# A four-layer graph network on one core: norms side by side, a constant row for edgeless nodes, one batch ahead

## The chip, the cores and the metric

The kernel runs on one core of a Trainium2 chip. The metric is the time of one execution in microseconds (us), as the device measures it. Engines are named as in the profile: PE (TensorE), DVE (VectorE), ACT (ScalarE), POOL (GpSimd) and SP (SyncE, which here issues DMAs).

## The reference

The graph has N = 12,500 nodes and E = 400,000 edges, sorted by their target `dst`, with F = 64 features in fp32. Four layers follow one another, each with a residual and a layer norm over the 64 features:

```python
x = _layernorm(x + _L0_gnn_ref(x, edge_index, ...))                    # edge MLP, maximum over a node's edges
x = _layernorm(x + _L1_gnn_ref(x, edge_index, edge_attr_64, u, ...))   # node MLP
x = _layernorm(x + _L2_gnn_ref(x, src, dst, ...))                      # mean over edges, gate, linear
x = _layernorm(x + _L3_gnn_ref(x, node_type_4, edge_type_8, ...))      # typed attention

# L1: comb = [x, mean of edge_attr over the edges that leave the node, u]
out = relu(relu(comb @ W1 + b1) @ W2 + b2)
# L3: softmax over the edges of a target node, per head, then a linear of the node's type
alpha = exp(a - amax[dst]) / denom[dst]
h = segment_sum(m * alpha, dst);  return typed_linear(h, Wa, ntype)
# dst is drawn as 12500 * uniform ** 2, so low nodes have many edges; a node without edges gets 0 from L0 and L3
```

## The kernel before, in words

Nodes lie 128 to a tile: `NT` = 98 tiles, 98 x 128 = 12,544 rows, of which the last 44 are padding. `NB` = 7 tiles make a batch, `NBAT` = 14 batches. Edges lie in 128 x 5 chains that run through the sorted list in `T` = 125 steps.

In order of time the program has these stages. Phase a sorts edges by source (to about 4.7 ms). Phase b computes the edge MLP of layer 0 and, along each chain, a running maximum, which it stores for every edge in the table `run0` in HBM. At a node's last edge the running value is the node's result. The first node stage reads it there, finishes layer 0, and computes layer 1. Phase c (running sums over gathered rows, `run2`), the second node stage, phase d (running softmax state, `run3`) and the third stage follow.

`node_rows` on POOL opens each node stage. It gathers the first rows of the chains (`heads`), writes the joined ones back, and then fetches one row for each node with 98 indirect DMAs of 128 rows (L660), at the indices `end_x`, which DVE forms from the degrees once, ahead of phase b. A batch waits for its seven DMAs. An edgeless node has `end_x` of some other edge or 0, and its row is multiplied by `dmask`, which is 0 for such a node and 1 for the others.

First node stage. On DVE `gather1(b)` multiplies the rows by `dmask`, adds `x`, forms the layer norm (`norm`: sum, subtract mean, square, sum of squares, root, reciprocal, product) into the first half of `comb[b % 3]` (L1549 to L1525), and the means of the edge attributes, `side` times `cnt`, into its second half (L1554). PE transposes the seven tiles of `comb` (L893), ACT copies them out (`node_columns`, L767), PE multiplies by `W1` (L1052), ACT applies bias and relu (`hidden1`, L773), PE multiplies by `W2` (L1059), ACT applies the relu into `yb` (`update1`, L784). Then `update1(b)` on DVE adds the input of the layer (L1560) and forms the second layer norm into `x_sb` (L1525). The square root of each norm is ACT's (`root`, L762), with a wait on DVE ahead of the reciprocal (L1524). `stages` sets the order on DVE:

```python
def stages(first, second):
    first(0)
    first(1)
    for b in range(NBAT):
        if b + 2 < NBAT:
            first(b + 2)
        second(b)
```

All engines run their instructions in the order of the program; semaphores tie them together. On PE the order is hidden matmuls of b, transposes of b + 1, update matmuls of b. SP writes each finished batch to the table `tab_x2`, which phase c gathers from; L1572 is the first wide operation of DVE behind the stage.

Third stage. `gather3(b)` on DVE divides the accumulated values by the softmax sum: a reciprocal (L1710), its product with `dmask` (L1711) and a wide product into `ya` (L1712). PE transposes (L1136), ACT copies (`columns3`, L877), PE multiplies by the four types' weights (L1143). `update3(b)` selects by node type (L1719, two products of 1024 and 768 columns from PSUM), sums over types (L1727 to L1729) and forms the norm. `stages` gives the order here too.

Of the kernel before, what the change touches and what calls it, by code (L numbers as in the profile page):

```python
# [69 lines left out]
def gnn_program(nc, x, src, dst, attr, etype, ntype, w, out):  # L70
# [14 lines left out]
    def scratch(name, shape, dt=F32):  # L85
        return nc.dram_tensor(name, shape, dt, kind="Internal").ap()
# [5 lines left out]
    run0 = scratch("run0", (E, F))  # L92
    tab_x2 = scratch("tab_x2", (NP, F))
    run2 = scratch("run2", (E, F))
    tab_q = scratch("tab_q", (NP, F))
    tab_t = scratch("tab_t", (NP * ET, 2 * F))
    run3 = scratch("run3", (E, ROW3))
# [7 lines left out]
    with ExitStack() as ctx, ExitStack() as ctx_a, ExitStack() as ctx_e, ExitStack() as ctx_b, ExitStack() as ctx_p, ExitStack() as ctx_0, ExitStack() as ctx_1, ExitStack() as ctx_2:  # L105
        def sb(name, shape, dt=F32, stack=ctx):
            return stack.enter_context(nc.sbuf_tensor(name, shape, dt))

        def sem(name):
            return ctx.enter_context(nc.semaphore(name))  # L110
# [70 lines left out]
        hcol = sb("hcol", [P, P], F32, A)  # L181
        cntp = sb("cntp", [P, SUB, NT], F32, A)
# [82 lines left out]
        N1 = ctx_1  # L265
        comb = [sb(f"comb{i}", [P, NB, 2 * F], F32, N1) for i in range(3)]
# [29 lines left out]
        p_oh, p_mm, p_ac, p_zero = [sem("p_" + n) for n in ("onehot", "sums", "added", "zeroed")]  # L296
# [12 lines left out]
        prv = sem("before_in")  # L309
        n_r = [sem(f"n_rows{b}") for b in range(NBAT)]  # L310
# [13 lines left out]
        ZR = 10  # L324
# [27 lines left out]
        def columns_made(b):  # L352
            return 3 * b if b else 1
# [61 lines left out]
        def _(sp):  # L415
# [5 lines left out]
            with nc.allow_non_contiguous_dma("one index of each row of chains"):  # L421
                sp.dma_start(before_i[1:P, 0:1], dst.rearrange("(p i) -> p i", p=P)[0:P - 1, SUB * CL - 1:SUB * CL]
                             ).then_inc(prv, 16)
            sp.dma_start(x_sb[:, 0:NT - 1, :], node_tiles(x[0:N - LAST, :])).then_inc(x_in, 16)
# [51 lines left out]
            def edge_io(c, side_done, run_done, run_d, width, with_side):  # L476
# [5 lines left out]
                def store(t, tp):  # L482
                    sp.dma_start(chains(run_d)[:, :, bass.ds(t * (KS * width), KS * width)],
                                 run_view(tp, width).rearrange("p s k f -> p s (k f)")).then_inc(r_out[tp], 16)
# [79 lines left out]
        def _(pool):  # L564
# [51 lines left out]
            pool.wait_ge(a_done, 1)  # L616
            pool.wait_ge(e0_z, 16 * T)
# [65 lines left out]
        def _(act):  # L683
# [96 lines left out]
            def update1(b):  # L780
                act.wait_ge(n_m["1"], update_made(b))
                if b >= 3:
                    act.wait_ge(n_use["1"], b - 2)
                act.activation(yb[b % 3][:], bank[0][:, 0:NB * F].rearrange("p (c f) -> p c f", c=NB), ACT.Relu  # L784
                               ).then_inc(n_ev["1"], 1)

            root("1", 0, 0)
            columns1(0)
            hidden1(0)
            root("1", 1, 0)  # L790
            columns1(1)
            for b in range(NBAT):
                if b + 2 < NBAT:
                    root("1", 2 + 2 * b, 0)
                update1(b)
                root("1", 3 + 2 * b if b + 2 < NBAT else NBAT + b, 4)
                if b + 1 < NBAT:
                    hidden1(b + 1)
                if b + 2 < NBAT:
                    columns1(b + 2)  # L800
# [87 lines left out]
        def _(pe):  # L888
# [8 lines left out]
            pe.wait_ge(pre, 5)  # L897
# [146 lines left out]
            def columns1(b):  # L1044
                pe.wait_ge(n_v["1"], b + 1)
                transposes(pair[0], comb[b % 3], 2 * F).then_inc(n_m["1"], 1)
# [102 lines left out]
        def _(v):  # L1149
# [31 lines left out]
            v.wait_ge(pre, 5)  # L1181
# [154 lines left out]
            link(TS(W(2), W(2), -1.0, 0.0, ALU.add, ALU.max))  # L1336
            link(v.tensor_copy(end_x[:, 0:NT], W(2)))
            link(TS(W(3), deg[:], 0.0, SKIP, ALU.is_equal, ALU.mult))
            link(TT(start_x[:], W(1), W(3), ALU.add))
            link(TS(dmask[:], deg[:], 1.0, None, ALU.min))  # L1340
            link(TS(W(4), deg[:], 1.0, None, ALU.max))
# [189 lines left out]
            def stages(first, second):  # L1531
                first(0)
                first(1)
                for b in range(NBAT):
                    if b + 2 < NBAT:
                        first(b + 2)
                    second(b)

# [7 lines left out]
            def gather1(b):  # L1546
                y, both = ya[b % 3][:], comb[b % 3]
                r = rows_in(b, 0)
                link1(TT(y, r[:, :, 0:F], spread(cols(dmask, b), F), ALU.mult))  # L1549
                link1(TT(y, y, x_rows(b), ALU.add))  # L1550
                if b >= 3:
                    v.wait_ge(n_m["1"], columns_made(b - 3))
                link1(norm("1", link1, y, 0, root_of("1"), both[:, :, 0:F]))
                TT(both[:, :, F:2 * F], side[:, b * NB:(b + 1) * NB, :], spread(cols(cnt, b), F), ALU.mult  # L1554
                   ).then_inc(n_v["1"], 1)

            def update1(b):
                y = yb[b % 3][:]
                v.wait_ge(n_ev["1"], update_done(b))
                link1(TT(y, y, comb[b % 3][:, :, 0:F], ALU.add))  # L1560
                norm("1", link1, y, 4, root_of("1"), x_rows(b)).then_inc(n_use["1"], 1)
                v.wait_ge(n_use["1"], b + 1)
# [4 lines left out]
            link1(v.memset(hTn[F:F + 1, :, :], 1.0))  # L1567
            stages(gather1, update1)
# [135 lines left out]
            def gather3(b):  # L1704
# [6 lines left out]
                link3(TT(inv, inv, spread(cols(dmask, b), H), ALU.mult))  # L1711
# [22 lines left out]
            stages(gather3, update3)  # L1734
# [29 lines left out]
```

## Time and profile before

| | before |
|---|---|
| time, median of 3 runs | 19635.21 us (19606.31 to 19637.1) |
| profiled execution | 19425.3 us |
| its span | 19423.5 us |
| mean granted clock of PE | 0.525 |
| PE busy | 4712.7 us (24%) |
| DVE busy | 7110.8 us (37%) |
| ACT busy | 1013.1 us (5%) |
| POOL busy | 13120.1 us (68%) |

The span is what the profiler saw between the first and the last instruction of the profiled execution; that execution's own time is 1.8 us longer. Times of single instructions are counted from the span's start. A clock of 0.5 means that PE ran at 1.2 GHz, 1.0 that it ran at 2.4 GHz; values between are means over a stretch.

### The profile page before, as it was taken

Reading aid. Unit: us, or ns where it says so; the run is one execution under the profiler, and the core shown is the slowest. Engines: PE = TensorE matmul, PEld = TensorE weight load, DVE = VectorE, ACT = ScalarE, POOL = GpSimd, SP = SyncE. Lnnn points to the kernel's source line nnn. Section 1 sums busy time; section 2 is a strip of 40 time slices with the busy share of each in tenths; the row PEclk is TensorE's granted clock in tenths of the full one; section 3 lists DMA queues with packets and bytes.
Section 4 is the critical chain, followed back from the end, with each engine's and each line's share of the span. In section 5 each row is a group of like instructions: output and inputs, shape, how many; then the busy total and the mean of one; then the engine's idle time right before and its main releaser. Section 6 shows DMA issues by size and latency. Waiting matters only on the chain.

```text
span 19423.5 us, 125968 instructions
## 1 busy us (share of the span) xinstructions
PE 4712.7 (24%) x20806; PEld 3710.9 (19%) x20806; DVE 7110.8 (37%) x16320; ACT 1013.1 (5%) x4397; POOL 13120.1 (68%) x13050
## 2 busy tenths in 40 slices
PE   3221221221666666666510000000032000000002
PEld 2100010000566665566410000000021000000001
DVE  5444444443333433333331111111123444444444
ACT  0000000000000000000000000000022000000000
POOL 4666666667666666666657777777755666666665
PEclk9655555555555555555555555555566555555555
DMA  2222222221333333333211121211123333333332
GB/s 71 76 70 68 69 69 67 66 70 51 93 93 91 91 92 93 92 93 93 71 41 45 47 47 47 47 47 47 45 84 121 97 97 97 95 95 97 97 95 55
DMA packets 1464730, 1467.46 MB, mean 76 GB/s; under 512 B 727134, under 2 KB 1226293, under 8 KB 1464536
## 3 DMA queue, kind: packets, MB, share of 16 engines
q1 hardware_dynamic: 1029704, 830.45, 14.2%
q0 software_dynamic: 416960, 533.81, 12.1%
q10 hardware_dynamic: 18000, 102.41, 1.3%
q8 instruction: 30, 0.49, 0.0%
q14 instruction: 36, 0.29, 0.0%
HBM read 863.04 MB, written 602.69 MB: 75 GB/s over the span
## 4 chain that ended last, share of the span: by engine, by line
issue 31%; another core or an unknown queue 19%; DVE 18%; POOL 17%; PE 10%; DVEq 2%; DMA 2%; ACT 1%; SPq 0%; POOLq 0%; ACTq 0%
POOL gat L643 16%; PE pair L1011 4%; DVE oh_lo L1294 2%; DVE prod L1306 2%; DVE oh_hi L1296 2%; PE bank L1000 2%; DVE cur L1391 1%; DVE run_sb L1661 1%; DMA gat<-tab_t,gi 1%; DVE ar L1684 1%; DVE ag_idx L1310 1%; PE bank L1002 1%; PE bank L988 1%; DVE run_sb L1693 1%
## 5 line engine op out<-in xcount | busy, mean ns | idle before, releaser
L600 POOL DMA_INDIRECT perm<-at,ag_idx x3125 | 3135.3, 1003 | 1575.6 <-issue 937.5
L643 POOL DMA_INDIRECT gat<-tab_b,gi x3125 | 3121.2, 999 | 1588.0 <-issue 968.1
L643 POOL DMA_INDIRECT gat<-tab_x,gi x3125 | 3307.4, 1058 | 1191.1 <-issue 1187.7
L643 POOL DMA_INDIRECT gat<-tab_t,gi x3125 | 3027.8, 969 | 1373.5 <-issue 902.5
L1032 PE MATMUL pair<-ident,tails 128*64 128x128 f32 (+1 forms) x20 | 4.9, 421 | 8795.8 <-DVE tails L1474 4423.6
L1011 PE MATMUL pair<-blk,ohb 128*128 128x65 f32 x7500 | 1765.3, 422 | 12.5 <-DVE ohb L1416 12.3
L1032 PEld LDWEIGHTS pair<-ident,tails 128*64 128x64 f32 (+1 forms) x20 | 3.1, 170 | 8797.5 <-DVE tails L1474 4424.4
L1584 DVE TENSOR_TENSOR run_sb<-p,gat 128x320 f32<-128x320 f32 x625 | 314.9, 504 | 3702.2 <-DMA gat<-tab_x,gi 3691.9
L1011 PEld LDWEIGHTS pair<-blk,ohb 128*128 128x128 f32 x7500 | 1645.8, 329 | 88.0 <-DVE ohb L1416 14.0
L961 PE MATMUL bank<-oh_s,lo_bf 128*128 128x490 bf16 x625 | 368.2, 589 | 3219.1 <-DVE prod L1306 2638.4
L1290 DVE TENSOR_TENSOR oh_s<-iota_bf,st_sh 128x490 bf16<-128x490 bf16 x625 | 417.6, 668 | 1760.3 <-remote 1431.9
L1677 DVE TENSOR_TENSOR pr<-gat,cur 128x320 f32<-128x320 f32 x625 | 308.5, 494 | 1590.4 <-DMA gat<-tab_t,gi 1111.5
L988 PE MATMUL bank<-ident,ub 128*128 128x128 f32 x1250 | 408.0, 430 | 1693.0 <-DVE ub L1449 979.5
L961 PEld LDWEIGHTS bank<-oh_s,lo_bf 128*128 128x128 bf16 x625 | 65.2, 104 | 3353.5 <-DVE prod L1306 2740.8
L1402 DVE TENSOR_TENSOR run_sb<-p,bank 128x320 f32<-128x320 f32 x625 | 302.3, 484 | 1055.8 <-remote 833.3
L1391 DVE COPY_PREDICATED cur<-pn,edge 128x320 f32<-128x320 int32 x1250 | 640.7, 513 | 112.5 <-issue 85.2
L1000 PE MATMUL bank<-w,hT 128*128 128x128 f32 x2500 | 662.8, 420 | 0.0
L1416 DVE SCALAR_TENSOR_TENSOR ohb<-iota_bf,lo_of,blk 128x640 f32<-128x640 bf16 x750 | 659.1, 879 | 4.9 <-issue 1.5
L1306 DVE TENSOR_TENSOR prod<-bank,oh_s 128x490 f32<-128x490 f32 x625 | 413.8, 662 | 569.2 <-remote 450.8
L1000 PEld LDWEIGHTS bank<-w,hT 128*128 128x128 f32 x2500 | 609.6, 334 | 23.6 <-issue 0.2
L1425 DVE TENSOR_TENSOR side<-side,pair 128x64 f32 x750 | 163.5, 218 | 1184.4 <-remote 698.0
L988 PEld LDWEIGHTS bank<-ident,ub 128*128 128x128 f32 x1250 | 201.7, 220 | 1769.0 <-issue 1768.8
(283 smaller groups left out, 9830.6 us busy)
## 6 DMA issues: line engine op xcount, KB each, us to landing
edge<-start_rows SPq DMA_DIRECT2D x250, 800.0 KB
run<-run_sb SPq DMA_DIRECT2D x250, 800.0 KB
blk<-perm SPq DMA_DIRECT2D x750, 165.0 KB
run<-run_sb SPq DMA_DIRECT2D x125, 900.0 KB
at<-in_edge_attr SPq DMA_DIRECT2D x625, 160.0 KB
start_rows<-zeros ACTq DMA_DIRECT2D x125, 800.0 KB
tab_t<-trow SPq DMA_DIRECT2D x98, 512.0 KB
perm<-at,ag_idx POOLq DMA_INDIRECT x3125
```

What stands on the lines that cost most here:

```text
L600: pool.indirect_dma_start(perm_d, rows(perm_d, ag_idx[tp][:, k, s:s + 1]), at[tp][:, s, k, :], None).then_inc(a_sc[tp], 16)
L643: pool.indirect_dma_start(gat[:, k, s, 0:width], None, table, rows(table, gi[tp][:, s, k:k + 1])).then_inc(g_in[k], 16)
L961: pe.matmul(acc, lo_bf[:], flat(oh_s[q][:]), start=False, stop=False, skip_group_check=True).then_inc(a_adv, 1)
L988: pe.transpose(bank[q][:, i * P:(i + 1) * P], ub[q][:, 2 * i:2 * i + 2, :].rearrange("p s f -> p (s f)"), ident[:])
L1000: pe.matmul(o[:, i * P:(i + 1) * P], hT[q][:, i, :], w2_0[:].rearrange("p a f -> p (a f)"), start=True, stop=True)
L1011: last = pe.matmul(pair[i % 2][:, 0:AGW], ohb[i % 2][:, s, :], blk[i][:, s, 0:AGW], start=(s == 0), stop=(s == SUB - 1))
L1290: TT(oh_s[q][:], spread_mid(iota_bf[:, 0:NT], SUB), spread(st_sh[tp][:, :, k], NT), ALU.is_equal).then_inc(a_oh, 1)
L1294: TT(oh_lo[q][:], spread_mid(iota_bf[:], SUB), spread(st_dl[tp][:, :, k], P), ALU.is_equal).then_inc(a_od, 1)
L1296: TT(oh_hi[q][:], spread_mid(iota_bf[:, 0:NT], SUB), spread(st_dh[tp][:, :, k], NT), ALU.is_equal).then_inc(a_od, 1)
L1306: TT(prod[q][:], bank[3][:, 0:SUB * NT].rearrange("p (s h) -> p s h", s=SUB), oh_s[q][:], ALU.mult).then_inc(a_prod, 1)
L1391: return v.copy_predicated(cur[:], spread(pn[tp][:, :, k].bitcast(I32), F), edge0[tp][:, :, k, :])
L1416: v.scalar_tensor_tensor(ohb[i % 2][:], spread_mid(iota_bf[:], SUB), lo_of[:, bass.ds(j, 1)], spread(blk[i][:, :, AGW], P), ALU.add, ALU.i ...
```

## The change

It has three parts.

1. First node stage. The layer norm of the layer's input for batch b + 2 (`open1`, `input1`) and the one of its result for batch b (`close1`, `output1`) lie side by side in one tile `yz` and are formed by the same operations, of 896 columns (`norms1`, `both1`). The first two inputs, the last one and the last three results are formed alone (`first1`, `second1`). ACT takes one root for both (`roots1`). The means of the edge attributes are formed once for all nodes, and ACT copies them into `comb` (`mean_columns`).
2. The tables `run0`, `run2` and `run3` get one row more, which SP fills from the tile `none` at the start of the program (zeros; for `run3` with ones for the softmax sums). The index of an edgeless node is E, that row. The products with `dmask` in `gather1` and `gather3` go.
3. The order in the third stage is `gather3(b + 1)`, `update3(b)`.

```diff
-    run0 = scratch("run0", (E, F))
+    run0 = scratch("run0", (E + 1, F))
     tab_x2 = scratch("tab_x2", (NP, F))
-    run2 = scratch("run2", (E, F))
+    run2 = scratch("run2", (E + 1, F))
     tab_q = scratch("tab_q", (NP, F))
     tab_t = scratch("tab_t", (NP * ET, 2 * F))
-    run3 = scratch("run3", (E, ROW3))
+    run3 = scratch("run3", (E + 1, ROW3))
...
+        none = sb("none", [1, 2, ROW3], F32, A)
...
+        yz = [sb(f"yz{i}", [P, 2, NB, F], F32, N1) for i in range(2)]
+        sq2 = sb("sq2", [P, 2, NB, F], F32, N1)
...
-        ZR = 10
+        ZR = 11
...
+            for run_d, which, width in ((run0, 0, F), (run2, 0, F), (run3, 1, ROW3)):
+                sp.dma_start(run_d[E:E + 1, :], none[:, which, 0:width]).then_inc(none_out, 16)
...
             pool.wait_ge(a_done, 1)
+            pool.wait_ge(none_out, 48)
             pool.wait_ge(e0_z, 16 * T)
             first_of_chains(tab_a, l_ao, 16)
...
             def update1(b):
                 act.wait_ge(n_m["1"], update_made(b))
+                if b >= 2:
+                    act.wait_ge(n_use["1"], b - 1)
+                act.activation(yz[b % 2][:, 1], bank[0][:, 0:NB * F].rearrange("p (c f) -> p c f", c=NB), ACT.Relu
+                               ).then_inc(n_ev["1"], 1)
+
+            def roots1(i, low, high):
+                act.wait_ge(n_s["1"], i + 1)
+                act.activation(sm[:, 4 + low:4 + high, :], sm[:, 2 + low:2 + high, :], ACT.Sqrt, bias=eps_c[:, 0:1],
+                               scale=1.0 / F).then_inc(n_rt["1"], 1)
+
+            def mean_columns(b):
                 if b >= 3:
-                    act.wait_ge(n_use["1"], b - 2)
-                act.activation(yb[b % 3][:], bank[0][:, 0:NB * F].rearrange("p (c f) -> p c f", c=NB), ACT.Relu
-                               ).then_inc(n_ev["1"], 1)
-
-            root("1", 0, 0)
+                    act.wait_ge(n_m["1"], columns_made(b - 3))
+                act.activation(comb[b % 3][:, :, F:2 * F], side[:, b * NB:(b + 1) * NB, :], ACT.Copy).then_inc(p_copy, 1)
+
+            act.wait_ge(p_mean, 1)
+            for b in range(3):
+                mean_columns(b)
+            roots1(0, 0, 1)
             columns1(0)
             hidden1(0)
-            root("1", 1, 0)
+            roots1(1, 0, 1)
             columns1(1)
-            for b in range(NBAT):
-                if b + 2 < NBAT:
-                    root("1", 2 + 2 * b, 0)
+            for b in range(NBAT - 3):
                 update1(b)
-                root("1", 3 + 2 * b if b + 2 < NBAT else NBAT + b, 4)
-                if b + 1 < NBAT:
-                    hidden1(b + 1)
-                if b + 2 < NBAT:
-                    columns1(b + 2)
+                roots1(b + 2, 0, 2)
+                hidden1(b + 1)
+                columns1(b + 2)
+                mean_columns(b + 3)
+            roots1(NBAT - 1, 0, 1)
+            update1(NBAT - 3)
+            hidden1(NBAT - 2)
+            columns1(NBAT - 1)
+            roots1(NBAT, 1, 2)
+            update1(NBAT - 2)
+            hidden1(NBAT - 1)
+            roots1(NBAT + 1, 1, 2)
+            update1(NBAT - 1)
+            roots1(NBAT + 2, 1, 2)
...
             def columns1(b):
                 pe.wait_ge(n_v["1"], b + 1)
+                pe.wait_ge(p_copy, b + 1)
                 transposes(pair[0], comb[b % 3], 2 * F).then_inc(n_m["1"], 1)
...
+            v.memset(none[:], 0.0).then_inc(pre, 1)
+            v.wait_ge(pre, 6)
+            v.memset(none[:, 1].rearrange("a (h d) -> a h d", h=H)[:, :, HD], 1.0).then_inc(zeroed, 1)
...
-            link(TS(W(2), W(2), -1.0, 0.0, ALU.add, ALU.max))
-            link(v.tensor_copy(end_x[:, 0:NT], W(2)))
             link(TS(W(3), deg[:], 0.0, SKIP, ALU.is_equal, ALU.mult))
             link(TT(start_x[:], W(1), W(3), ALU.add))
             link(TS(dmask[:], deg[:], 1.0, None, ALU.min))
+            link(TS(W(2), W(2), -1.0 - E, None, ALU.add))
+            link(TT(W(2), W(2), dmask[:], ALU.mult))
+            link(TS(end_x[:, 0:NT], W(2), float(E), None, ALU.add))
...
-            def stages(first, second):
-                first(0)
-                first(1)
-                for b in range(NBAT):
-                    if b + 2 < NBAT:
-                        first(b + 2)
-                    second(b)
-
             link1, link2, link3 = [Link(v, ch_n[c], 0) for c in "123"]
             roots = {c: 0 for c in "123"}
 
@@ -1543,29 +1566,70 @@
                 roots[c] += 1
                 return roots[c]
 
-            def gather1(b):
-                y, both = ya[b % 3][:], comb[b % 3]
+            def open1(b, slot):
                 r = rows_in(b, 0)
-                link1(TT(y, r[:, :, 0:F], spread(cols(dmask, b), F), ALU.mult))
-                link1(TT(y, y, x_rows(b), ALU.add))
+                return TT(yz[slot][:, 0], r[:, :, 0:F], x_rows(b), ALU.add)
+
+            def close1(b):
+                z = yz[b % 2][:, 1]
+                v.wait_ge(n_ev["1"], update_done(b))
+                return TT(z, z, comb[b % 3][:, :, 0:F], ALU.add)
+
+            def norms1(i, slot, low, high):
+
+                y = yz[slot][:, low:high]
+                s2 = sq2[:, low:high]
+                mean, var, std, scale = [sm[:, 2 * n + low:2 * n + high, :] for n in range(4)]
+                link1(v.tensor_reduce(mean, y, AX, ALU.add))
+                link1(TS(mean, mean, -1.0 / F, None, ALU.mult))
+                link1(TT(y, y, spread(mean, F), ALU.add))
+                link1(TT(s2, y, y, ALU.mult))
+                v.tensor_reduce(var, s2, AX, ALU.add).then_inc(n_s["1"], 1)
+                v.wait_ge(n_rt["1"], i + 1)
+                link1(v.reciprocal(scale, std))
+
+            def input1(b, slot):
                 if b >= 3:
                     v.wait_ge(n_m["1"], columns_made(b - 3))
-                link1(norm("1", link1, y, 0, root_of("1"), both[:, :, 0:F]))
-                TT(both[:, :, F:2 * F], side[:, b * NB:(b + 1) * NB, :], spread(cols(cnt, b), F), ALU.mult
-                   ).then_inc(n_v["1"], 1)
-
-            def update1(b):
-                y = yb[b % 3][:]
-                v.wait_ge(n_ev["1"], update_done(b))
-                link1(TT(y, y, comb[b % 3][:, :, 0:F], ALU.add))
-                norm("1", link1, y, 4, root_of("1"), x_rows(b)).then_inc(n_use["1"], 1)
+                TT(comb[b % 3][:, :, 0:F], yz[slot][:, 0], spread(sm[:, 6, :], F), ALU.mult).then_inc(n_v["1"], 1)
+
+            def output1(b):
+                TT(x_rows(b), yz[b % 2][:, 1], spread(sm[:, 7, :], F), ALU.mult).then_inc(n_use["1"], 1)
+
+            def first1(b, i, slot):
+                link1(open1(b, slot))
+                norms1(i, slot, 0, 1)
+                input1(b, slot)
+                v.wait_ge(n_v["1"], b + 1)
+
+            def both1(b):
+                link1(open1(b + 2, b % 2))
+                link1(close1(b))
+                norms1(b + 2, b % 2, 0, 2)
+                input1(b + 2, b % 2)
+                output1(b)
+                v.wait_ge(n_v["1"], b + 3)
+                v.wait_ge(n_use["1"], b + 1)
+
+            def second1(b, i):
+                link1(close1(b))
+                norms1(i, b % 2, 1, 2)
+                output1(b)
                 v.wait_ge(n_use["1"], b + 1)
 
             klink(TS(cnt[:], cnt[:], 1.0, None, ALU.max))
             klink(v.reciprocal(cnt[:], cnt[:]))
             carry(0, F, 1, b_s)
-            link1(v.memset(hTn[F:F + 1, :, :], 1.0))
-            stages(gather1, update1)
+            link1(TT(side[:], side[:], spread(cnt[:], F), ALU.mult))
+            v.memset(hTn[F:F + 1, :, :], 1.0).then_inc(p_mean, 1)
+            v.wait_ge(p_mean, 1)
+            first1(0, 0, 0)
+            first1(1, 1, 1)
+            for b in range(NBAT - 3):
+                both1(b)
+            first1(NBAT - 1, NBAT - 1, (NBAT - 3) % 2)
+            for b in range(NBAT - 3, NBAT):
+                second1(b, b + 3)
 
 
             v.wait_ge(n_out["1"], 16 * NBAT)
@@ -1708,7 +1772,6 @@
                     v.wait_ge(n_v["3"], b - 2)
                     v.wait_ge(n_m["3"], (b - 3) * 2 + 1)
                 link3(v.reciprocal(inv, a[:, :, :, HD]))
-                link3(TT(inv, inv, spread(cols(dmask, b), H), ALU.mult))
                 TT(ya[b % 3][:].rearrange("p c (h d) -> p c h d", h=H), a[:, :, :, 0:HD], spread(inv, HD), ALU.mult
                    ).then_inc(n_v["3"], 1)
 
@@ -1731,7 +1794,11 @@
                 v.wait_ge(n_use["3"], b + 1)
 
             carry(2, H * HR, 2, d_acc)
-            stages(gather3, update3)
+            gather3(0)
+            for b in range(NBAT):
+                if b + 1 < NBAT:
+                    gather3(b + 1)
+                update3(b)
```

## Rows read from the trace of the kernel before

**Rows 1.** The chain that ended last, by engine, over the whole span.

```profile
issue 31%; another core or an unknown queue 19%; DVE 18%; POOL 17%; PE 10%; DVEq 2%; DMA 2%; ACT 1%; SPq 0%; POOLq 0%; ACTq 0%
```

**Rows 2.** Busy time by stretch: length; PE, PEld, DVE, ACT, POOL; clock, DMA, GB/s.

```profile
9606.00:9720.00 114.00, 22.66 (x68) 13.81 (x68) 25.75 (x48) 7.06 (x16) 86.77 (x90) 0.51 0.15 28
9720.00:9857.00 137.00, 84.17 (x282) 53.46 (x282) 106.15 (x204) 35.38 (x86) 0.00 (x0) 0.61 0.09 21
19182.00:19296.00 114.00, 25.55 (x70) 17.72 (x70) 26.02 (x44) 4.67 (x9) 86.54 (x90) 0.50 0.20 33
19296.00:19424.00 128.00, 85.79 (x224) 60.00 (x224) 101.38 (x167) 14.14 (x34) 0.00 (x0) 0.50 0.10 22
```

**Rows 3.** Time order, ACT, first node stage: start, duration, operation, [idle before and releaser].

```profile
9658.57 0.54 ACT L784 ACTIVATE yb<-bank 128x448 f32<-128x448 f32 x1 [30.00 <-remote]
...
9671.17 1.15 ACT L773 ACTIVATE hTn<-pair,c 64x512 f32<-64x512 f32 x2 [8.23 <-remote]
...
9727.87 0.54 ACT L784 ACTIVATE yb<-bank 128x448 f32<-128x448 f32 x1 [37.33 <-remote]
```

**Rows 4.** Time order, PE, first node stage.

```profile
9621.27 1.73 PE L893 MATMUL pair<-ident,comb 128*128 128x128 f32 x7 [3.08 <-issue]
9622.79 3.08 PE L1059 MATMUL bank<-w,hTn 65*128 65x64 f32 x14
9625.80 3.25 PE L1052 MATMUL pair<-cT,w 128*64 128x512 f32 x4
...
9740.32 0.98 PE L893 MATMUL pair<-ident,comb 128*128 128x128 f32 x7
...
9848.49 2.42 PE L1059 MATMUL bank<-w,hTn 65*128 65x64 f32 x14 [2.39 <-ACT hTn L773]
```

**Rows 5.** Groups by line, first node stage: busy, mean ns of one | idle before.

```profile
L1521 DVE TENSOR_TENSOR sq<-yb 128x448 f32<-128x448 f32 x14 | 8.7, 625 | 0.5
```

**Rows 6.** Time order, DVE, second half and end of the first node stage.

```profile
9728.44 0.62 DVE L1560 TENSOR_TENSOR yb<-yb,comb 128x448 f32<-128x448 f32 x1 [36.29 <-ACT yb L784]
...
9851.59 0.62 DVE L1560 TENSOR_TENSOR yb<-yb,comb 128x448 f32<-128x448 f32 x1 [3.29 <-ACT yb L784]
...
9855.65 0.62 DVE L1525 TENSOR_TENSOR x_sb<-yb,sm 128x448 f32<-128x448 f32 x1
9858.98 6.69 DVE L1572 TENSOR_TENSOR x_sb<-x_sb,blin 128x6272 f32<-128x6272 f32 x1 [2.71 <-DMA tab_x<-x_sb]
```

**Rows 7.** Time order, third stage, all engines.

```profile
19291.51 2.21 DVE L1719 TENSOR_TENSOR sel<-pair,nmask 128x1024 f32<-128x1024 f32 x2 [35.88 <-remote]
...
19334.76 2.21 DVE L1719 TENSOR_TENSOR sel<-pair,nmask 128x1024 f32<-128x1024 f32 x2
19337.01 1.09 DVE L1727 TENSOR_TENSOR sel<-sel 128x896 f32<-128x896 f32 x1
19337.12 6.31 PE L1143 MATMUL pair<-w_a,cT 64*128 64x256 f32 x14 [1.94 <-DVE sel L1719]
19343.36 1.70 PE L1136 MATMUL bank<-ident,ya 128*64 128x128 f32 x7
19343.88 0.19 DVE L1711 TENSOR_TENSOR s<-s,dmask 128x28 f32<-128x28 f32 x1
19344.64 2.21 DVE L1719 TENSOR_TENSOR sel<-pair,nmask 128x1024 f32<-128x1024 f32 x2
19345.10 0.96 ACT L877 ACTIVATE cT<-bank 64x512 f32<-64x512 f32 x2 [2.51 <-PE bank L1136]
```

**Rows 8.** Time order, POOL, row gathers of the first and third stage, 98 each.

```profile
9718.96 0.94 POOL L660 DMA_INDIRECT r<-run,end_x  x1 [0.30 <-issue]
...
19203.41 1.44 POOL L660 DMA_INDIRECT r<-run,end_x  x1 [0.30 <-issue]
```

**Rows 9.** Time order, start of the program: SP's early loads, POOL's first scatter.

```profile
61.22 6.36 SPq L437 DMA_DIRECT2D at<-in_edge_attr  x10
...
128.81 1.45 POOL L600 DMA_INDIRECT perm<-at,ag_idx  x1 [123.44 <-DVE ag_idx L1310]
```

More of the change, by code:

```diff
@@ L295, in gnn_program @@
         p_ld = [sem(f"p_block{i}") for i in range(PER)]
-        p_oh, p_mm, p_ac, p_zero = [sem("p_" + n) for n in ("onehot", "sums", "added", "zeroed")]
+        p_oh, p_mm, p_ac, p_zero, p_mean, p_copy = [sem("p_" + n) for n in ("onehot", "sums", "added", "zeroed", "means", "mean_cols")]
         fr, fr_w, scat = sem("first_rows_in"), sem("first_rows_out"), sem("starts_scattered")
@@ L309, in gnn_program @@
         prv = sem("before_in")
+        none_out = sem("edgeless_rows_out")
         n_r = [sem(f"n_rows{b}") for b in range(NBAT)]
@@ L482, in store @@
                 def store(t, tp):
-                    sp.dma_start(chains(run_d)[:, :, bass.ds(t * (KS * width), KS * width)],
+                    sp.dma_start(chains(run_d[0:E, :])[:, :, bass.ds(t * (KS * width), KS * width)],
                                  run_view(tp, width).rearrange("p s k f -> p s (k f)")).then_inc(r_out[tp], 16)
@@ L896, in _ @@
             pe.wait_ge(cst_v, 3)
-            pe.wait_ge(pre, 5)
+            pe.wait_ge(pre, 6)
             def weights():
@@ L1180, in _ @@
             v.memset(before_i[:, 0:1], -1).then_inc(zeroed, 1)
-            v.wait_ge(pre, 5)
+            v.memset(none[:], 0.0).then_inc(pre, 1)
+            v.wait_ge(pre, 6)
+            v.memset(none[:, 1].rearrange("a (h d) -> a h d", h=H)[:, :, HD], 1.0).then_inc(zeroed, 1)
             link = Link(v, ch_pre, 0)
```

## The prediction

> **What bounds the kernel now.** I read the page's chain first, then the busy time by stage, then the time order of ACT, PE and DVE inside the two stages that the change touches. The chain [rows 1] has no single engine in front; almost all of it lies in the four edge loops, which the diff leaves alone. What it edits lies in two short stretches, the first node stage (9606 to 9857) and the third (19182 to the end), 251 and 242 us of 19,423.5.
>
> Each of the two falls into halves [rows 2]. In the first (9606 to 9720, 19182 to 19296) POOL issues 90 of its 98 row gathers without a pause and DVE is busy for 26 us of 114. In the second POOL issues nothing and DVE is busy for 106 of 137 us and 101 of 128. The reader should see in [rows 3] why the first halves idle: `update1(0)` on ACT waits only for PE's counter. PE's record has those matmuls through at 9622.79 + 3.08 = 9625.87 [rows 4], yet ACT starts at 9658.57, and four such waits of 8 to 37 us follow one another (three of them stand in the rows). POOL's last gather starts at 9718.96 [rows 8]; ACT gets the next count at 9727.87 and from then on the stage runs without such gaps. So in the first half PE's counts arrive late, whatever DVE does, and only `update1(0)` is done by 9728. In the second half DVE sets the pace: from the close of batch 1 (9728.44) to that of batch 13 (9851.59) twelve steps take 123.2 us [rows 6], while PE and ACT work one batch or more ahead.
>
> **The change part by part.** *Two norms in one.* A step of DVE has 14 wide operations of 448 columns now, at 0.625 us [rows 5] and some 0.03 of gap. Afterwards it has four of 448 (open, close, input, output) and four of 896 (two sums, subtract, square). A 896-column operation takes 1.09 us in the third stage [rows 7], not 1.25. The two small operations and the trip to ACT for the root come once, not twice. From the start of a close to the end of its output is 9851.59 to 9855.65 + 0.62, 4.68 us [rows 6]; with the four wide operations longer by 1.09 - 0.625 = 0.47 each it is 6.55 to the end of the input product, then output and open, 0.66 each: DVE alone would take 7.9 us a step.
>
> But the order of the program now puts PE between two steps. `input1(b+2)` stands behind `close1(b)`, and PE's `update1(b+1)` matmuls stand behind the transposes of `columns1(b+2)`, which wait for that input. Before, the gather of batch b+2 ran ahead of the update of b, so those transposes were done early. Now the wait in `close1(b+1)` ends with: transposes and update matmuls back to back, 9621.27 to 9625.87, 4.60 us [rows 4], 0.54 for ACT's relu, 0.03 to DVE [rows 3, 6], and 0.1 as an estimate for the other two hand-overs. ACT's hidden relu (1.15 us, [rows 3]) and DVE's output and open (1.3) hide beside the transposes. A step takes 6.55 + 0.1 + 4.60 + 0.57 = 11.8 us. That is longer than the old average of 123.2 / 12 = 10.3.
>
> Ten such steps are left at 9728.44 if the first half gets as far as now. Nine from close to close take 106.5; the tenth up to its input 6.55. Then the tail: update of 11 done after 4.7, hidden of 12 3.25 [rows 4], its relu 1.15, update 3.1, hidden of 13 3.25, relu 1.15, update 3.1, relu 0.6, and close to output 4.68: 25.0. Together 138.1, to 9866.5, against 9856.3 now: +10. The lower bound is PE at its upper clock level. The transposes fell to 0.98 where 6.4 us of matmuls stood right ahead of them, and the last update took 2.42 [rows 4]; the clock granted over that half is 0.61, between 1.2 and 2.4 GHz [rows 2]. With both short, a step is 10.6 and the half ends 2 us before now. I take the slow rows, because the transposes now come first after PE's pause.
>
> The first half stays as it is: +-0. POOL's 98 gathers are untouched, and the chain of counts is the same three for each batch. One step more or fewer by 9728 is worth 11.8, which is the bound on both sides.
>
> *Means once.* One product of 6272 columns (6.69 us for that size, [rows 6]) replaces 14 products in the steps; it runs while POOL writes the joined heads and fetches the first rows, before 9606. ACT copies the means instead (0.54 for 448 columns, [rows 3]) in its pause ahead of the relu. Without that cover each would add its 0.54 to a step, 6 in all.
>
> *The constant row.* N is 12,500 and the tables hold 98 x 128 = 12,544 rows, and by the way in which `dst` is drawn the thinnest nodes expect 16 edges: the masks, and now the extra row, serve the 44 padding rows. The gathers stay 98 of 128 rows. Of the new work, three small DMAs and one wait precede the loads on SP's queue. SP's last early load is issued at 61.22 + 6.36 and POOL's first scatter is at 128.81 [rows 9], so 61 us cover them; uncovered they would cost some 2 us, three issues of at most 0.64 (6.36 / 10). The one index operation more on DVE runs once, ahead of the edge loops, and is a fraction of a us. Zero for both.
>
> *Third stage.* The mask product goes, 0.19 + 0.03 a batch [rows 7]. Nine gathers lie in the half that DVE paces: -2.0. One batch ahead instead of two moves the transposes of b+1 right ahead of the select of b: 1.70 + 0.96 [rows 7] and three hand-overs put the 6.31 us of matmuls at 2.9 to 9.2 after the start of the select. DVE returns at 9.88 - 0.22 = 9.66, so PE stays hidden by 0.5. The last step, without a gather on DVE, waits some 0.2 for it: -1.8. The first half of this stage is +-0 again, one update or 9.7 either way.
>
> What speaks against wide operations: POOL's gather took 0.94 alone and 1.44 beside the 896-column product of [rows 7] and its neighbours [rows 8]. The Trainium skill, "GPSIMD Engine Reference", section "Key points", says that GpSimd shares its SBUF interfaces with VectorE and contends with VectorE instructions of two SBUF inputs. By it the one or two wide steps of the first half end the gathers up to 1 us later, and the sum would be +9 instead of +8; the trace agrees with the direction.
>
> Sum: +10 - 1.8 = +8 on the profiled execution's 19,425.3, so 19,433. That execution is 210 us under the median of the three runs shown (19,635.2). I carry the difference over: 19,643.
>
> **The rivals.** *PE at its upper level.* The trip between two steps takes 3.4 instead of 4.6: -2 - 1.8, 19,631. For it: transposes at 0.98 in several steps. Against: they came behind 6.4 us of matmuls, which is no longer their place.
>
> *Slower: the first halves complete fewer steps.* The place is the wait in ACT's relu and in the third stage's select, while POOL gathers. In the first stage the transposes of batch 2 were issued ahead of the first close and now stand behind it, so late counts that overlapped could follow one another. In the third stage the select of b+1 now waits for two late counts in a row, those of its transposes and of its products, where the first of them came a batch earlier. Each lost step costs 11.8 there and 9.7 in the third stage. Now one close is through by the gathers' end, and the third select started at 19291.51 [rows 7]. It decides when three of the four are lost: +8 + 31 = +39; all four give 19,684. Against: after the last gather at 9718.96 the counts were there within 9 us.
>
> *Faster: the counts come in time.* Then ten steps run from 9627 on, end of stage near 9627 + 118 + 25 + 7 = 9777, -79 us; both stages together up to -170: 19,465 to 19,556. Against: the gathers that stand beside the late counts are untouched. The Trainium skill, "Perfetto Trace Analysis", section "Tensor Engine Instruction (MATMUL, LD_WEIGHTS)", has the count pushed as soon as PSUM acknowledges the write, which alone would give this case; the trace disagrees by 33 us at `update1(0)`.
>
> *The constant row does nothing* beyond the padding rows. I hold this for certain, and it is in the sum.
>
> **How the numbers follow.** A difference under 0.2% (39 us) can't be told from none here. My forecast (+8) has 0.56; PE at its upper level 0.18; fewer steps 0.11, of which 0.08 beyond the bound; counts in time 0.06; 0.09 is for what I don't see, such as the shifted addresses of the tables behind the longer `run0` and `run2`: 0.04 faster, 0.01 same, 0.04 slower. Faster 0.10, same 0.56 + 0.18 + 0.03 + 0.01 = 0.78, slower 0.12. The range takes the low bounds (-2 - 2 - 11.8 - 9.7 = -26) and the high ones (+10 - 2 + 1 + 11.8 + 9.7 = +31) and 16 us on each side for the spread of the runs (19,606 to 19,637): 19,593 to 19,682. I go to 19,585 and 19,695, which takes in all but one of the lost steps and about half of what I don't see; some 0.15 stays outside.
>
> **What would show it.** Steps of 10.6 to 12 us between two closes once POOL is done, with DVE idle some 4 us ahead of the close, released by ACT's relu, and four DVE operations of about 1.09. Steps of 8 would refute the trip through PE. In the third stage steps of 9.66 and no wait ahead of the select. Four late counts or so in each first half. Wrong would make me: gaps in the first halves that shrink or grow by more than a step or two, or an edge loop whose length changes.

## The result, and the profile after

The changed kernel takes 19645.3 us, the median of 20 runs (19612.74 to 19674.42), where the kernel before took 19617.35 (20 runs, 19577.26 to 19655.92). The ratio is 1.0014, with a 95% interval of 1.0008 to 1.002: 28 us slower, between 16 and 39, under the 0.2% that the prediction took as its bound. The forecast was 19,643 us, of which +8 were the change.

The two profiled executions can't be subtracted as wholes. Their spans, 19671.5 and 19423.5 us, differ by 248 us, most of it in edge loops with the same code: the sort takes 4693.7 us here and 4587.4 there. The kernel before itself had medians of 19432.42 and 19598.39 us in two later comparisons, on two chips, so that much of this is not the change's. So I compare stage by stage, with POOL's gathers as marks. The first node stage, from the first gather of the heads to the first gather of the next loop, grew from 284.2 to 297.7 us; the third, from its first gather of the heads to the end, from 273.3 to 274.5. That is +14.7. In both traces one close of the first stage is through when the row gathers end, so like stands beside like.

The same four stretches as in [rows 2], in the changed kernel (columns as there):

```profile
9796.00:9910.00 114.00, 20.87 (x61) 12.46 (x61) 16.06 (x27) 7.15 (x15) 86.73 (x90) 0.51 0.16 28
9910.00:10057.00 147.00, 84.57 (x289) 57.03 (x289) 87.76 (x132) 39.88 (x87) 0.10 (x1) 0.56 0.09 21
19429.00:19543.00 114.00, 25.57 (x70) 17.68 (x70) 19.85 (x32) 4.67 (x9) 86.52 (x90) 0.50 0.20 33
19543.00:19671.00 128.00, 86.39 (x224) 59.96 (x224) 104.78 (x164) 14.14 (x34) 0.00 (x0) 0.50 0.10 22
```

The first half is as long as before, POOL just as dense. In the second half of the first stage DVE has 18 us less to do than in [rows 2], and yet from the last row gather to the end of the last output it takes 10054.15 - 9910.10 = 144.1 us instead of 136.4. The reason is in one step of it, in time order, first DVE, then PE, then ACT:

```profile
9929.76 0.62 DVE L1576 TENSOR_TENSOR yz<-yz,comb 128x448 f32<-128x448 f32 x1 [4.18 <-ACT yz L791]
9930.42 1.08 DVE L1583 TENSOR_REDUCE sm<-yz 128x14 f32<-128x896 f32 x1
...
9935.74 0.62 DVE L1594 TENSOR_TENSOR comb<-yz,sm 128x448 f32<-128x448 f32 x1
9936.28 0.62 DVE L1597 TENSOR_TENSOR x_sb<-yz,sm 128x448 f32<-128x448 f32 x1
9936.99 0.63 DVE L1571 TENSOR_TENSOR yz<-r,x_sb 128x448 f32<-128x448 f32 x1
9941.80 0.62 DVE L1576 TENSOR_TENSOR yz<-yz,comb 128x448 f32<-128x448 f32 x1 [4.18 <-ACT yz L791]
```

```profile
9936.51 1.73 PE L920 MATMUL pair<-ident,comb 128*128 128x128 f32 x7 [4.25 <-DVE comb L1594]
9938.02 3.09 PE L1087 MATMUL bank<-w,hTn 65*128 65x64 f32 x14
9941.04 3.25 PE L1080 MATMUL pair<-cT,w 128*64 128x512 f32 x4
```

```profile
9941.15 0.54 ACT L791 ACTIVATE yz<-bank 128x448 f32<-128x448 f32 x1 [1.44 <-PE bank L1087]
```

From close to close it is 9941.80 - 9929.76 = 12.04 us. The input is there at 9936.36; transposes and update matmuls follow one another from 9936.51 to 9941.11; ACT's relu lets the close start at 9941.80. DVE stands idle for 4.18 us in each step.

The first half shows the late counts again (a count is the semaphore step behind PE's matmuls, for which ACT waits), in ACT's time order (compare [rows 3]):

```profile
9847.75 0.54 ACT L791 ACTIVATE yz<-bank 128x448 f32<-128x448 f32 x1 [33.65 <-issue]
...
9860.38 1.15 ACT L780 ACTIVATE hTn<-pair,c 64x512 f32<-64x512 f32 x2 [6.31 <-remote]
...
9917.08 0.54 ACT L791 ACTIVATE yz<-bank 128x448 f32<-128x448 f32 x1 [37.06 <-remote]
```

Counted from the first row gather (9786.07 here, 9595.89 before), the last of these is at 131.0, against 132.0 before. The first half of the first stage gave and took nothing.

What the forecast did not have is ahead of that half. DVE, then POOL, at the heads:

```profile
9771.85 6.68 DVE L1623 TENSOR_TENSOR side<-side,cnt 128x6272 f32<-128x6272 f32 x1
```

```profile
9772.80 6.63 POOL L663 DMA_INDIRECT run<-heads,joined_x  x1 [2.95 <-DVE heads L1531]
9779.74 1.00 POOL L663 DMA_INDIRECT run<-heads,joined_x  x1 [0.30 <-issue]
```

POOL's first write of the joined heads starts beside DVE's product of the means and ends 0.9 us after it. Its neighbour takes 1.00. Those 5.6 us delay all 98 row gathers.

In the second half of the third stage a step is 9.65 us (9.88 before), and only the last select waits:

```profile
19640.78 2.21 DVE L1782 TENSOR_TENSOR sel<-pair,nmask 128x1024 f32<-128x1024 f32 x2
...
19650.43 2.21 DVE L1782 TENSOR_TENSOR sel<-pair,nmask 128x1024 f32<-128x1024 f32 x2
...
19659.83 2.22 DVE L1782 TENSOR_TENSOR sel<-pair,nmask 128x1024 f32<-128x1024 f32 x2 [0.69 <-PE pair L1171]
```

### The profile page after: what moved, and what is told of

It is laid out like the page before. It is cut to its first block, busy times and chain, and to the rows that moved or that the text cites. A ratio compares the mean times of both kernels' runs of the same rounds, so it can differ in the third digit from the quotient of the medians.

```text
span 19671.5 us, 125884 instructions
## 1 busy us (share of the span) xinstructions
PE 4715.3 (24%) x20806; PEld 3714.6 (19%) x20806; DVE 7094.8 (36%) x16216; ACT 1020.5 (5%) x4400; POOL 13135.7 (67%) x13050
## 4 chain that ended last, share of the span: by engine, by line
issue 31%; another core or an unknown queue 19%; POOL 19%; DVE 17%; PE 9%; DVEq 2%; DMA 2%; ACT 1%; SPq 1%; POOLq 0%; ACTq 0%
POOL gat L650 18%; PE pair L1038 3%; DVE oh_lo L1324 2%; DVE prod L1336 2%; DVE oh_hi L1326 2%; PE bank L1027 1%; DVE run_sb L1725 1%; DVE ag_idx L1340 1%; DVE ar L1748 1%; DVE cur L1422 1%; DMA gat<-tab_t,gi 1%; PE bank L1029 1%; PE bank L1015 1%; DVE run_sb L1757 1%
```

## The experiments

My theory: the first stage pays for PE's trip between two steps and for the means' product beside POOL, and both stages lose most of their first half because PE's counts come late while POOL issues gathers without a pause. Stage lengths below are read as above; the same code differs by up to 8 us from kernel to kernel (the third stage of the first two edits, 267.0 and 270.1, is that of the changed kernel, 274.5), for closes and selects get through beside the gathers earlier or later. Ratios are to runs of the kernel before on the same chip.

| kernel | ratio (95%) | first stage | third stage |
|---|---|---|---|
| before | 1 | 284.2 | 273.3 |
| changed | 1.0014 (1.0008 to 1.002) | 297.7 | 274.5 |
| input three ahead | 0.9984 (0.9975 to 0.9993) | 254.5 | 267.0 |
| means on ACT | 1.0004 (0.9995 to 1.0014) | 286.1 | 270.1 |
| wait for all rows | 1.0032 (1.0021 to 1.0042) | 319.8 | 295.8 |
| constant row alone, on before | 1.0002 (0.9993 to 1.0011) | 272.7 | 273.0 |
| three ahead, means on ACT | 0.9986 (0.9977 to 0.9995) | 251.5 | 274.4 |
| update matmuls twice | one run | 340.5 | 274.5 |
| rows with pauses | 0.9925 (0.991 to 0.994) | 210.4 | 192.6 |
| three ahead, means on ACT, pauses | 0.9922 (0.9907 to 0.9937) | 207.7 | 193.0 |
| pauses alone, on before | 0.9932 (0.9919 to 0.9946) | 203.2 | 203.0 |
| as two above, half the pauses | 0.9913 (0.9899 to 0.9926) | 185.2 | 185.1 |
| and third stage two ahead | 0.9942 (0.9926 to 0.9959) | 186.9 | 201.2 |

**Input three batches ahead.** `both1(b)` opens batch b + 3, a third `first1` goes ahead, and ACT's root moves behind the copies:

```diff
-                link1(open1(b + 2, b % 2))
+                link1(open1(b + 3, b % 2))
...
                 update1(b)
-                roots1(b + 2, 0, 2)
                 hidden1(b + 1)
                 columns1(b + 2)
+                roots1(b + 3, 0, 2)
                 mean_columns(b + 3)
```

> The changed kernel with the layer's input formed three batches ahead of the update instead of two (ACT's root moved behind the columns of the step). Theory, the trip through PE sets the step: transposes and update matmuls no longer stand between input and close, PE needs 1.73 + 3.09 + 3.25 = 8.07 us a step and DVE 7.9, so a step falls from 12.03 to 8.1 to 8.8, the first node stage ends some 33 us earlier than in the changed kernel, and the time is 0.998 to 0.999 of the kernel before. Rival, the wide operations or PE's low clock set it: the step stays at 11 or more and the stage moves by less than 10 us. In both the first half stays bound by PE's late counts, one close by the end of the row gathers.

The first stage fell by 43 us. In DVE's time order the close stands right behind the open, with no wait:

```profile
9773.59 0.63 DVE L1571 TENSOR_TENSOR yz<-r,x_sb 128x448 f32<-128x448 f32 x1
9774.25 0.62 DVE L1576 TENSOR_TENSOR yz<-yz,comb 128x448 f32<-128x448 f32 x1
```

The step is 7.89 us, what DVE's own operations take. From the third close to the twelfth it takes 70.3 us instead of 108.3, 38 less. Some 6 more come from a second close that got through beside the gathers in this trace, where the first update's count was 9.2 us behind PE's recorded end (9600.12 + 3.09 = 9603.21) instead of 31.8. PE's and ACT's time order at that update, ACT's first line released by the transposes:

```profile
9600.12 3.09 PE L1087 MATMUL bank<-w,hTn 65*128 65x64 f32 x14
```

```profile
9600.37 0.98 ACT L774 ACTIVATE cT<-pair 128x512 f32<-128x512 f32 x2 [2.81 <-PE pair L920]
...
9612.38 0.54 ACT L791 ACTIVATE yz<-bank 128x448 f32<-128x448 f32 x1 [6.59 <-remote]
```

In time the ratio fell from 1.0014 to 0.9984, clear of both intervals. The wide operations themselves cost nothing extra: the trip through PE was the price. ACT's root moved in the same edit, so the two were not tried apart.

**Means scaled by ACT.** DVE's product goes, and ACT's copy of a batch becomes seven, one for each tile, with `cnt` as their scale.

```diff
-            link1(TT(side[:], side[:], spread(cnt[:], F), ALU.mult))
...
-                act.activation(comb[b % 3][:, :, F:2 * F], side[:, b * NB:(b + 1) * NB, :], ACT.Copy).then_inc(p_copy, 1)
+                for i in range(NB):
+                    last = act.activation(comb[b % 3][:, i, F:2 * F], side[:, b * NB + i, :], ACT.Copy,
+                                          scale=cnt[:, b * NB + i:b * NB + i + 1])
+                last.then_inc(p_copy, 1)
```

> The changed kernel without DVE's product of 6272 columns: ACT scales the means when it copies them, seven small operations a batch. Theory, DVE's one long operation keeps POOL from issuing: the first write of the joined heads falls from 6.63 us to 1.0, the row gathers start 5.6 us earlier after the heads, and the first node stage is 5.6 us shorter; steps stay at 12.03 because ACT's copies (7 x 0.22 = 1.5 us as an estimate) lie in its idle 5.46 us. Rival, the long first write is a matter of its own DMA: it stays at 6 us and nothing moves.

POOL's time order:

```profile
9574.72 1.02 POOL L663 DMA_INDIRECT run<-heads,joined_x  x1 [2.87 <-DVE heads L1534]
9576.05 1.00 POOL L663 DMA_INDIRECT run<-heads,joined_x  x1 [0.31 <-issue]
```

The long first write is gone, and the row gathers start 17.7 us after the heads instead of 23.4. The stage is 11.6 shorter; the other 6 are again a second close that got through beside the gathers, which moves from trace to trace. In time, 1.0004 against 1.0014, the two intervals overlap.

**Wait for all rows.** DVE waits for the last rows ahead of `first1(0)` and of `gather3(0)`.

```diff
+            v.wait_ge(n_r[NBAT - 1], 16 * NB)
             first1(0, 0, 0)
...
+            v.wait_ge(n_r[NBAT - 1], 16 * NB * 3)
             gather3(0)
```

> The changed kernel with DVE waiting for all 98 row gathers before the first batch of the first node stage, and again of the third. Theory L, PE's counts come late while POOL gathers, in every execution: only one close and three selects are lost, the first stage ends some 22 us later, the third some 21, the time is 43 us above the changed kernel (ratio to before 1.0035), and in the trace no count is late. Rival P, the late counts belong to the profiled execution alone: without the profiler nine steps of 12.03 and ten of 9.65 would lie beside the gathers, and waiting costs some 200 us in time (ratio to before 1.011) while the trace shows only 43.

Throwing the overlap away costs 22.1 and 21.3 us in the trace, and 0.0018, 35 us, in time (2 to 66 by the ends of the two intervals). So the runs without a profiler lose their first halves too; a loss of 200 us is excluded. Beside no gathers the counts are on time: here ACT's first update follows the end of its matmuls (9758.81 + 3.08 = 9761.89) by 0.04 us.

```profile
9758.81 3.08 PE L1087 MATMUL bank<-w,hTn 65*128 65x64 f32 x14
```

```profile
9761.93 0.54 ACT L791 ACTIVATE yz<-bank 128x448 f32<-128x448 f32 x1 [1.90 <-PE bank L1087]
```

**The constant row alone**, put into the kernel before: the longer tables, the three DMAs, the index arithmetic, and no products with `dmask`.

> The kernel before with the constant row alone (longer tables, three small DMAs, index arithmetic, no products with dmask). Theory, it costs nothing and takes 0.66 us from a step of the first node stage and 0.22 from one of the third: steps 10.64 to 9.98 and 9.88 to 9.66, 9 us in all, time within 0.2% of before (ratio 0.9995). Rival, the longer tables shift the addresses of what lies behind them and the edge loops pay for it: ratio 1.0005 to 1.002, with a loop of gathers from a shifted table that is longer than before in the trace.

Steps are 9.98 us, as expected. In time it can't be told from no change. Longer tables may cost the edge loops something within the interval, -14 to +21 us, which their single traced executions can't show.

**Both edits together.**

> Both of the first two edits on the changed kernel: input three batches ahead, means scaled by ACT and not by DVE. If they add up, the first node stage is the 254.5 us of the three-ahead kernel (from the first gather of heads to the first gather of the next loop) less 5.6, some 249, and the ratio to before is 0.998. Rival: ACT's seven copies (1.5 us) now lie in a step of 7.9 us and stretch it, 10 steps by up to 1.5, so that the gain of 5.6 is used up.

251.5 us: the step stays 7.89 with ACT's copies in it, and the row gathers start 5.4 us earlier, but one close fewer got through beside them, which gave part of it back.

**Update matmuls twice.** Each of the seven tiles' update matmuls is issued a second time, with the same result.

```diff
-                for i in range(NB):
+                for i in list(range(NB)) * 2:
```

> The changed kernel with the 14 update matmuls of a batch of the first node stage issued twice (same result). Theory I, beside the gathers PE needs some 2.5 to 2.8 us for each matmul, whatever its record shows (34.6 and 38.5 us for the 14 update matmuls, 18.2 for the 7 transposes, 12.6 for the 4 hidden ones): the first close comes 70 us later than the second transposes' count instead of 35, at about 97 us after the first row gather, and the second close only after the gathers. Rival II, the count itself is held whatever stands ahead of it: the first close moves by 3 us only, to about 65. In both a step behind the gathers grows by 3.1 to 15.1 us.

PE's and ACT's time order at the first update:

```profile
9764.78 6.07 PE L1087 MATMUL bank<-w,hTn 65*128 65x64 f32 x28
```

```profile
9841.23 0.54 ACT L791 ACTIVATE yz<-bank 128x448 f32<-128x448 f32 x1 [75.23 <-remote]
```

The wait doubles with the matmuls. By its record PE is through with them at 9770.85; the count lets ACT go 76 us after that of the transposes ahead of them, 103.4 us after the first row gather (97 expected, 61.7 in the changed kernel). That is 2.7 us for each of 28 matmuls. A count held as such would have moved by 3. It is one trace, but 76 us lie far outside what the 14 matmuls took elsewhere (12.0 us with input three ahead, 34.6 in the changed kernel).

**Rows with pauses.** POOL waits after each batch of seven row gathers until they have landed.

```diff
                                             ).then_inc(n_r[t // NB], 16)
+                    if t % NB == NB - 1:
+                        pool.wait_ge(n_r[t // NB], 16 * NB * (n + 1))
```

> The changed kernel with POOL waiting, after each batch of seven row gathers, until its rows have landed (in all three node stages); gathers of a stage take some 14 x 1.8 = 25 us longer. Theory I, PE's counts are late because POOL issues without a pause, and a pause of some 2 us lets them through: steps of 12 us beside the gathers, some eight or nine more by their end in the first stage and in the third, ratio to before 0.993 to 0.997. Rival II, what holds the counts needs far longer to drain (in the changed kernel the last ones came 7 us after the last gather): nothing passes earlier and each stage is longer by some 25 us, ratio 1.003 to 1.006.

This is the largest effect of the study, from a wait that was added. POOL's and ACT's time order:

```profile
9726.10 1.28 POOL L667 DMA_INDIRECT r<-run,end_x  x1 [1.71 <-DMA r<-run,end_x]
```

```profile
9747.66 0.54 ACT L793 ACTIVATE yz<-bank 128x448 f32<-128x448 f32 x1 [1.90 <-PE bank L1089]
...
9759.88 0.54 ACT L793 ACTIVATE yz<-bank 128x448 f32<-128x448 f32 x1 [1.44 <-PE bank L1089]
...
9771.93 0.54 ACT L793 ACTIVATE yz<-bank 128x448 f32<-128x448 f32 x1 [1.44 <-PE bank L1089]
```

Pauses of 1.7 to 3.1 us stretch the row gathers from 124.0 to 161.8 us, and beside them steps of 12 us run through. Only 25.3 us are left behind the last gather, instead of 150.3; in the third stage 23.7 instead of 128.8. Expected was 0.993 to 0.997; it is 0.9925. The pause stands in the second node stage too, where it gains nothing: that stage takes 516.1 us, 517.2 without.

**Pauses on the other versions.**

> Input three batches ahead, means scaled by ACT, and POOL's pause after each batch of row gathers. Theory I: steps of 8 us can't run ahead of the rows, which arrive every 10.7 us, so the first stage ends some 30 us behind the last gather and the third some 35: ratio to before 0.990 to 0.995. Rival II: the pauses bring nothing, and the ratio is that of the unpaced one plus 0.003 to 0.004.

> The kernel before with nothing but POOL's pause after each batch of seven row gathers. Theory I, once the counts are in time the rows set the pace (a batch every 11 to 12 us), so that its steps of 10.64 us keep up as well as the changed kernel's of 12.03: first node stage 17.7 + 160 + 27 = 205 us, third 193, ratio 0.992, as of the changed kernel with the pause, and the change is worth nothing there. Rival: the late counts hang on something that the change brought into the steps (POOL and DVE side by side), and the kernel before gains clearly less, ratio 0.995 or more.

With pauses the rows set the pace, and a faster step is worth nothing: 207.7 and 193.0 us with input three ahead, 210.4 and 192.6 without. The kernel before, with nothing but the pause, has the same sum of both stages, 406.2 us against 403.0; its first stage is 7 us shorter than the changed kernel's, which has the long write beside the means' product, and its third 10 longer.

**Half the pauses**, after every 14 row gathers.

> Input three batches ahead, means scaled by ACT, and a pause only after every second batch, so 14 row gathers (17.5 us) between two pauses. In the unpaced kernels the counts were in time for the first 28 us of the gathers. Theory: then 17.5 us can't build up a delay that a pause of some 2 us doesn't clear, the gathers of a stage take some 14 us less than with every pause, and both stages end as much earlier: ratio 0.990 to 0.992. Rival: a delay builds up between the pauses, PE gets through only near a pause, and the ratio is 0.993 to 0.996.

```profile
9631.26 1.28 POOL L667 DMA_INDIRECT r<-run,end_x  x1 [1.64 <-DMA r<-run,end_x]
...
9651.01 1.28 POOL L667 DMA_INDIRECT r<-run,end_x  x1 [1.73 <-DMA r<-run,end_x]
```

Pauses of 1.7 us after every second batch are enough: the stages take 185.2 and 185.1 us. At 0.9913 this is the fastest version of the study, faster than both kernels; its interval overlaps those with all pauses.

**Third stage two ahead again**, on that version.

> The kernel with a pause after every 14 row gathers, with the third stage's old order (two batches ahead), its mask product left out as in the changed kernel. Theory, with counts in time the order decides how many updates are left when the last rows land: three with two ahead (batches 11 to 13), two with one ahead, so the third stage grows by one step, 9.7 us, from 185 to 195 us, all of it behind the last row gather (23.7 to some 33). Rival: the mask product and not the order made the third stage of the paced kernel before longer, and the stage stays at 185. The time can't tell 10 us from none well; the trace decides.

The stage is 16 us longer, all behind the last row gather (40.5 us for 23.7). The first select comes 29.7 us after the first row gather instead of 20.2, the one step of the theory; the other 7 us are a single gap, from the second select to the third, of 17.7 us where the steps around it take some 11. What made it was not tried. In time the version is at 0.9942 against 0.9913, more than 16 us would give (0.0008), and the two intervals touch. Once counts are in time the order matters, and by these traces one ahead is the better.

## Why the prediction was right, point by point

**The trip through PE** held: 12.04 us a step where 11.8 was forecast, DVE idle for 4.18 where "some 4", released by ACT's relu. From the close of batch 1 to the end of the last output it was 10054.15 - 9917.73 = 136.4 us, 138.1 in the forecast, 127.8 before: +8.6 for +10. PE at its upper level did not happen: in all ten steps the transposes took 1.73 us, and the granted clock of that half fell from 0.61 to 0.56. The step with input three ahead shows the other number of the forecast, DVE's own 7.9 us.

**The first half** of the first stage stayed as it was, for the reason given: POOL's gathers are untouched. Waiting for all rows, the doubled matmuls and the pauses show that reason, and that it isn't the profiler's. "The counts come in time" was set aside rightly for this change, and its price was of the right size: pauses took 169 us off the two stages (297.7 + 274.5 to 210.4 + 192.6) where I had worked out up to 170.

**Means once** was the term that failed. I cost the product of 6272 columns at zero because it runs while POOL writes the joined heads. That write was no cover but what it blocked: 6.63 us for 1.02, +5.6. I had weighed the same effect on the row gathers (0.94 to 1.44 us, at most 1 us in all) and had not put it to the longest operation of the change. The Trainium skill, "GPSIMD Engine Reference", section "Key points", says that GpSimd shares its SBUF interfaces with VectorE; this trace agrees, with 5.6 us for one product of two SBUF inputs.

**The constant row** is nothing in time, as forecast, and its saved products are worth the 0.66 and 0.23 us a step that they took.

**The third stage** has the steps forecast, 9.65 for 9.66. Its last select waits 0.69 us instead of 0.2, and the fourth select starts 20.9 us after the last row gather instead of 19.1. So it gained nothing, +1.2 for -1.8, within the scatter of that stage. The rival of fewer steps shows in this trace: the third select starts 127.4 us after the first row gather, behind the last gather, where before it started at 119.4, ahead of it. The next one makes up most of that. The order alone does not decide that, for with input three ahead and with the means on ACT, where the third stage is the same, three selects are ahead of it again.

**The sum.** +8 was forecast, 14.7 can be found in the two stages (+13.5 and +1.2), 28 was measured, from 16 up. Of the 20 us between forecast and measurement the product beside POOL accounts for 5.6. That the time itself was met within 3 us (19,643 for 19645.3) is luck: the median of three runs that the sum started from lay 18 us above that of twenty, and the change came out 20 us dearer. Where the rest lies stays open. The second node stage, with the same code, takes 517.2 us for 513.5, and 510.4 to 525.1 over the other traces. Addresses shifted by the longer tables are one candidate, and the constant row alone, at 1.0002, neither shows nor excludes it. The traces bound it no closer: the three edge loops behind the sort take 13,497.1 us in the kernel before and 13,520.3 in it with pauses, both with the old tables, and with the longer ones 13,517.2 (constant row alone) and 13,496.7 (input three ahead).

## What to carry to other kernels

An operation merged or moved for one engine changes what stands between two steps on the others: follow the new order to the next wait before the saved work is counted. An operation costed at nothing because it lies beside another engine's work has to be checked against what the two share. Where waits end at a time that no record explains, look at which engine is busy without a pause meanwhile; a short added wait there was worth more than five times what the change cost.

## What the runs showed of the hardware that was not expected

Beside POOL's indirect DMAs, issued every 1.25 us without a pause, PE's counts were in time up to the transposes of the second batch, 27 us after the first row gather. From then on they came late. How late the next one came differs from trace to trace: 31.8 us behind PE's recorded end in the changed kernel, 9.2 with input three ahead, 3.3 with the means on ACT. With the delay built up they came as if each matmul took 2.5 to 2.8 us: 34.6 and 38.5 us for 14 and 76.2 for 28, while PE's records show 3.1, 3.3 and 6.1 us. A pause of 1.7 us after 14 gathers was enough to keep nearly all of them in time. Whether PE itself is slow there or only its counts are, and whether POOL's issuing does it or its DMAs in flight (the pause stops both), the runs don't tell. The Trainium skill, "Perfetto Trace Analysis", section "Tensor Engine Instruction (MATMUL, LD_WEIGHTS)", has the semaphore updated once PSUM acknowledges the write; beside idle POOL the trace agrees (0.04 us). Beside gathers without a pause it does not, if PE's recorded ends, which the profile models, are right there.
